# A vision tower on one core: the loop over image pairs is cut at another place, and fetched leaf rows are scaled on ScalarE and added in by TensorE

## The chip, the cores and the metric

The kernel runs on one core of a Trainium2 chip. The metric is the device time of one execution in microseconds (us). A core has five engines that run side by side, each with its own queue of instructions that it works through in order: TensorE (PE, matmuls; its weight loads are recorded apart as PEld), VectorE (DVE), ScalarE (ACT), GpSimd (POOL) and SyncE (SP, which issues most transfers). They wait for each other by semaphores. Matmul results land in the accumulation banks (PSUM): here two for `out_acc`, four for `hid_ps`, two for `front`.

## What is computed

64 images are cut into 196 patches each and embedded (768 to 256). One attention block and one feed-forward block of eight binary trees follow, both on layer-normalised input:

```python
h = _L0_tok_ref(x, L0_tok_W, L0_tok_b)
h = h + _L0_attn_ref(_layernorm(h, axis=-1), ...)
h = h + _L0_ffn_ref(_layernorm(h, axis=-1), L0_ffn_W_in, L0_ffn_b_in, L0_ffn_W_out)
```

In the feed-forward block each of the eight trees has 127 inner nodes and 128 leaves. A token walks down seven steps, by the sign of each node's logit, and only the nodes on its path count:

```python
logits = x @ W_in.T + b_in
decisions = (logits > 0)
acts = silu(logits)
...
masked = acts * stop_gradient(dmap)
out = masked.reshape(B, WIDTH) @ W_out.T
```

Matrices are in float32; the kernel splits each operand into a high and a low part and runs three matmuls per product (`product`): high by low, low by high, high by high.

## The kernel before

A unit is two images (T = 392 tokens); there are 32. Tokens stand in four groups of 98 where they lie on partitions. For each unit the work is: `embed` (six pieces of 128 inputs, split by `x_high` on ScalarE and `x_low` on VectorE), a normalisation (`turn_h` turns h so that tokens lie on partitions, `norm_stats` and `norm_moments` on VectorE, `norm_roots` on GpSimd, `norm_apply` on ScalarE, `turn_xn` and `turn_normed` back), the attention (`make_base`, `make_v`, `make_u`, `scores`, `mix`, `project_o`, with their VectorE and ScalarE parts), a second normalisation (`turn_h`, the same chain, `turn_ffn_x`), and the eight trees.

For a tree t: `tree_logits` into `hid_ps`; `decisions` (VectorE) gives the signs; `silu_tree` (ScalarE) the activations; `tree_visits` finds by one matmul which nodes are on the path; `mask` (VectorE) zeroes the others; `hid_high` (ScalarE) and `hid_low` (VectorE) split the result; `tree_out` adds it into `out_acc`. Trees 4 to 7 have both halves, inner nodes and leaves, done that way. In trees 0 to 3 only the inner nodes are; a token reaches just one leaf of them, which is fetched: `find_leaf` (TensorE) and `leaf_number` (ScalarE) give its number, `fetch_rows` (GpSimd, four indirect transfers a tree) brings the leaf's input and output weights, 513 numbers a token, into `leaf_rows`; `leaf_dots` (VectorE) gives its logit, `leaf_silu` (ScalarE) the activation. Then `leaf_add` on VectorE multiplies the output weights by it and adds them into `leaf_sum`, `turn_leaf_sum` turns the sum of all four trees on TensorE into `hid_ps`, `leaf_keep` adds it to `h_kept`, and `final` adds `out_acc`.

The order on each engine is written out by hand in a function `body(i, n)`, once per engine: trees of unit i are laced into embedding and attention of unit n = i + 1. The 32 units take 33 bodies; 30 of them are one hardware loop. The first and second are written out, since weights are still loaded and split there (`late_splits` on GpSimd, pieces 0 to 13). `embed`, both normalisations and the attention share the two `front` banks; `hid_ps` belongs to the trees. GpSimd also turns the key by its position (`rotate_k`, lines 332 to 335), VectorE the query (`rotate_q`, the same lines). Eight row slots hold two trees' rows: the fetch for tree s waits for `leaf_added` of tree s - 2.

Lines to know: 1124, 1125 and 1126 are the three matmuls of `product`; 1152 `turn_h`; 1159 the turning back; 1338 `find_leaf`; 1350 `turn_leaf_sum`; 984 and 982 `leaf_add`; 993 `leaf_keep`; 948 `mask`; 793 every low part and 503 every high part; 462 and 464 `fetch_rows`.

Of the kernel before, what the change touches and what calls it, by code (L numbers as in the profile page):

```python
# [32 lines left out]
P = 128  # L33
# [30 lines left out]
ROW_SLOTS = 2 * GATHERED  # L64
# [12 lines left out]
HALVES = halves_before(TREES)  # L77

# [32 lines left out]
def vit_tower(nc, x, cols, tok_w, uv_w, o_w, in_w, out_w, rel, rope, anc, ident_in, out):  # L111
    ctx = ExitStack()
    with ctx:
# [48 lines left out]
        leaf_sum = sb("leaf_sum", [HALF, GROUPS, D], F32)  # L162
# [24 lines left out]
        leaf_in_raw = leaf_x[:, 0:GATHERED * D].rearrange("p (s m n) -> p s m n", s=GATHERED, m=DC)  # L187
# [46 lines left out]
        dotted, leaf_active, leaf_added = sem("dotted"), sem("leaf_active"), sem("leaf_added")  # L234
        leaf_turned, leaf_kept, held_ok = sem("leaf_turned"), sem("leaf_kept"), sem("held_ok")
# [57 lines left out]
        def late_parts(n, part):  # L293
# [6 lines left out]
            if LATE_PARTS[n] == 1:  # L300
# [4 lines left out]
                for row, leaf, step, rows in LEAF_RUNS]  # L305

# [34 lines left out]
        def _(sp):  # L341
# [49 lines left out]
            for t in range(GATHERED):  # L391
                sp.dma_start(leaf_in_raw[:, t], in_w[:, t, :, P:2 * P]).then_inc(raw_rows_in, 16)
                sp.dma_start(leaf_rows[:, t, ROW_IN:ROW], out_w[:, t, 1]).then_inc(raw_rows_in, 16)
# [10 lines left out]
            load_x(1, range(XRING, XC))  # L404
            load_late(range(LATE_EARLY, PIECES))
            load_x(2, range(XRING))
            store(0)
            with sp.Fori(1, UNITS - 2) as i:
                load_x(i + 1, range(XRING, XC))
                load_x(i + 2, range(XRING))  # L410
                store(i)
            load_x(UNITS - 1, range(XRING, XC))
            store(UNITS - 2)
# [5 lines left out]
        def _(pool):  # L419
# [24 lines left out]
            def rotate_k(n):  # L444
                if n is None:
                    return
                if first(n):
                    pool.wait_ge(tables_in, TABLE_DMAS * 16)
                rotate(pool, n, 1, k_step)

            def fetch_rows(i, s):

                if i is None:
                    return
                if first(i) and s == 0:
                    pool.wait_ge(table_ok, GATHERED * 16)
                pool.wait_ge(leaf_at_ok, GATHERED * i + s + 1)
                if GROUPS * (s + 1) > ROW_SLOTS or not first(i):
                    pool.wait_ge(leaf_added, GROUPS * (GATHERED * i + s + 1) - ROW_SLOTS)
                if s > 0 or not first(i):  # L460
                    pool.wait_ge(held_ok, GATHERED * i + s)
                pool.tensor_tensor(held[:, :], minus_half[:, 0:1], minus_half[:, 0:1], ALU.mult).then_inc(held_ok, 1)  # L462
                for g in range(GROUPS):
                    pool.indirect_dma_start(  # L464
                        row_slot(s, g), None, table,
                        bass.IndirectOffsetOnAxis(ap=leaf_at[:, s, g:g + 1], axis=0),
                        element_offset=s * P * ROW).then_inc(row_landed(i, s, g)[0], 16)

            def late_splits(i, k):

                if i is None:
                    split_late(LATE_SPLITS[0][k])
                elif first(i):
                    split_late(LATE_SPLITS[1][k])

            def body(i, n):
                fetch_rows(i, 0)
                norm_roots(n, 0)
                late_splits(i, 0)
                late_splits(i, 1)  # L480
                fetch_rows(i, 1)
                late_splits(i, 2)
                fetch_rows(i, 2)
                rotate_k(n)
                late_splits(i, 3)
                fetch_rows(i, 3)
                late_splits(i, 4)
                norm_roots(n, 1)
# [1041 lines left out]
```

## Time and profile before

| | before |
|---|---|
| median of 3 runs | 2260.17 us (2259.42 to 2260.37) |
| profiled execution | 2260.14 us, of which its span 2258.3 |
| TensorE busy | 2050.4 us, 91% of the span |
| VectorE busy | 1830.8 us, 81% |
| ScalarE busy | 1222.5 us, 54% |
| GpSimd busy | 858.6 us, 38% |
| mean granted TensorE clock | 0.977 of full |

GpSimd's share is mostly the 512 indirect transfers of the rows. The span runs from the first to the last instruction. Busy shares are means over the whole span; a matmul is recorded from its start to its modelled end, and the next one starts well before, so TensorE's busy time says little of how fast it works. The distance between starts does. The waits of an engine are listed with the instruction that ended them.

### The profile page before, as it was taken

What the parts mean: (1) busy time and instruction counts of PE and PEld (TensorE: products, weight loads), DVE (VectorE), ACT (ScalarE), POOL (GpSimd) and SP (SyncE); (2) the same over time, 40 slices, a digit from 0 to 9 for tenths busy, and PEclk for the clock granted to TensorE, in tenths of its full rate; (3) what the DMA queues carried; (4) which work ended last, traced back from release to release, by engine and by line L of the source; (5) the groups of instructions that cost most, each with busy time, mean ns of one, the idle gap of its engine ahead of it and who ended that gap; (6) DMA issues with size and microseconds to landing.
All of it is one profiled execution on the core that took longest, in us unless ns stands there. A gap on an engine that the chain in (4) does not pass through costs nothing.

```text
span 2258.3 us, 40669 instructions
## 1 busy us (share of the span) xinstructions
PE 2050.4 (91%) x12488; PEld 1870.5 (83%) x12488; DVE 1830.8 (81%) x4658; ACT 1222.5 (54%) x2573; POOL 858.6 (38%) x1001
## 2 busy tenths in 40 slices
PE   6789999999999999999999999999999999999997
PEld 5688888888888888888888888888888888888886
DVE  4578788888888888878888878888888888788886
ACT  5345655555655555555556555556555556555553
POOL 3554443234433234432334432344432344332343
PEclk8889999999999999999999999999999999999999
DMA  5222322212322212322223221223222223222122
GB/s 143 67 68 69 86 72 78 64 54 75 85 71 72 67 53 78 85 71 61 70 54 85 82 74 57 64 64 85 76 78 59 60 68 85 71 73 70 51 67 72
DMA packets 81987, 162.96 MB, mean 72 GB/s; under 512 B 17102, under 2 KB 48048, under 8 KB 81968
## 3 DMA queue, kind: packets, MB, share of 16 engines
q0 software_dynamic: 40960, 103.02, 16.8%
q1 hardware_dynamic: 41008, 59.71, 8.9%
q8 instruction: 9, 0.15, 0.0%
q14 instruction: 10, 0.08, 0.0%
HBM read 148.76 MB, written 13.90 MB: 72 GB/s over the span
## 4 chain that ended last, share of the span: by engine, by line
issue 36%; PE 24%; DVE 16%; POOL 11%; ACT 11%; DMA 1%; ACTq 0%; DVEq 0%; POOLq 0%; SPq 0%
POOL leaf_rows L464 6%; PE front L1124 4%; PE front L1126 4%; PE front L1125 4%; ACT leaf_x L542 3%; POOL inv_root L436 3%; DVE leaf_sum L984 2%; PE front L1159 2%; PE hid_ps L1124 2%; DVE tok_major L333 2%; DVE v_lo L793 2%; POOL held L462 2%; PE hid_ps L1125 2%; PE hid_ps L1126 2%; DVE stats L810 2%
## 5 line engine op out<-in xcount | busy, mean ns | idle before, releaser
L464 POOL DMA_INDIRECT leaf_rows<-leaf_table,leaf_at x512 | 514.1, 1004 | 167.3 <-issue 167.3
L436 POOL TENSOR_TENSOR inv_root<-to_root,minus_half 98x8 f32<-98x8 f32 x64 | 118.5, 1852 | 733.3 <-DVE to_root L833 620.5
L1124 PE MATMUL hid_ps<-ffn_x,in_lo 128*128 128x392 f32 x768 | 283.5, 369 | 59.4 <-DVE ffn_x L793 44.6
L503 ACT ACTIVATE hid_hi<-hid 128x392 fp32r<-128x392 f32 (+1 forms) x256 | 177.0, 692 | 253.1 <-PE out_acc L1126 206.5
L1124 PE MATMUL out_acc<-hid_hi,outw_lo 128*128 128x392 f32 x768 | 296.9, 387 | 0.6 <-DVE hid_lo L793 0.6
L1125 PE MATMUL out_acc<-hid_lo,outw_hi 128*128 128x392 f32 x768 | 269.9, 351 | 0.0
L1126 PE MATMUL out_acc<-hid_hi,outw_hi 128*128 128x392 f32 x768 | 268.2, 349 | 0.0
L1125 PE MATMUL hid_ps<-ffn_x,in_hi 128*128 128x392 f32 x768 | 264.9, 345 | 0.0
L1126 PE MATMUL hid_ps<-ffn_x,in_hi 128*128 128x392 f32 x768 | 263.3, 343 | 0.0
L932 DVE TENSOR_SCALAR decide<-hid_ps,col 128x392 bf16<-128x392 f32 x256 | 159.2, 622 | 83.0 <-PE hid_ps L1126 83.0
L462 POOL TENSOR_TENSOR held<-minus_half 98x1 f32<-98x1 f32 x128 | 57.9, 453 | 435.5 <-ACT leaf_at L673 317.4
L793 DVE TENSOR_TENSOR hid_lo<-hid,hid_hi 128x392 fp32r<-128x392 f32 (+1 forms) x256 | 195.4, 764 | 21.5 <-ACT hid_hi L503 21.5
L1124 PEld LDWEIGHTS hid_ps<-ffn_x,in_lo 128*128 128x128 f32 x768 | 148.7, 194 | 69.6 <-DVE ffn_x L793 50.7
L948 DVE SCALAR_TENSOR_TENSOR hid<-hid_ps,hid 128x392 f32<-128x392 f32 x384 | 200.3, 556 | 0.0
L967 DVE CUSTOM_DVE_ANT_0 leaf_rows<-leaf_rows,leaf_x 98x257 f32<-98x257 f32 x512 | 189.9, 427 | 2.2 <-DMA leaf_rows<-leaf_table,leaf_at 2.1
L655 ACT ACTIVATE hid<-hid_ps,col 128x392 f32<-128x392 f32 x256 | 149.3, 584 | 57.6 <-DVE decide L932 57.5
L984 DVE SCALAR_TENSOR_TENSOR leaf_sum<-leaf_rows,leaf_act,leaf_sum 98x256 f32<-98x256 f32 x384 | 160.0, 479 | 0.3 <-ACT leaf_act L681 0.3
L793 DVE TENSOR_TENSOR x_lo<-x_raw,x_hi 128x392 fp32r<-128x392 f32 x192 | 105.6, 564 | 63.6 <-ACT x_hi L503 63.1
L1124 PE MATMUL front<-kern_parts,v_lo 98*128 98x196 f32 x512 | 142.4, 278 | 13.0 <-DVE kern_parts L793 13.0
L1124 PEld LDWEIGHTS out_acc<-hid_hi,outw_lo 128*128 128x128 f32 x768 | 150.1, 195 | 1.4 <-DVE hid_lo L793 1.2
L1125 PEld LDWEIGHTS out_acc<-hid_lo,outw_hi 128*128 128x128 f32 x768 | 151.1, 197 | 0.0
L1126 PEld LDWEIGHTS out_acc<-hid_hi,outw_hi 128*128 128x128 f32 x768 | 150.4, 196 | 0.0
(143 smaller groups left out, 5775.9 us busy)
## 6 DMA issues: line engine op xcount, KB each, us to landing
x_raw<-x SPq DMA_DIRECT2D x192, 196.0 KB, 2.5
out<-out_stage SPq DMA_DIRECT2D x32, 392.0 KB, 2.4
leaf_rows<-leaf_table,leaf_at POOLq DMA_INDIRECT x512, 3.4
leaf_table<-leaf_rows SPq DMA_DIRECT2D x4, 256.5 KB, 4.3
out_stage<-in_w SPq DMA_DIRECT2D x4, 256.0 KB, 2.9
tok_major<-tok_w SPq DMA_DIRECT2D x3, 256.0 KB, 4.3
late_raw<-out_w SPq DMA_DIRECT2D x6, 128.0 KB
u<-uv_w SPq DMA_DIRECT2D x1, 576.0 KB, 4.2
```

The costliest lines, as they stand in the source:

```text
L436: pool.tensor_tensor(inv_root[:, 0:size], to_root[:, 0:size], minus_half[:, 0:size], ALU.pow).then_inc(roots_ok, 1)
L464: pool.indirect_dma_start(row_slot(s, g), None, table, bass.IndirectOffsetOnAxis(ap=leaf_at[:, s, g:g + 1], axis=0), element_offset=s * P ...
L503: act.activation(out, src, ACT.Copy).then_inc(done, 1)
L655: act.activation(hid_t[:, t % 2, b], hid_ps[:, t % 2, b, 0:T], ACT.Silu, bias=bias).then_inc(activated, 1)
L793: dve.tensor_tensor(out, src, hi.bitcast(F32), ALU.subtract).then_inc(done, 1)
L932: dve.tensor_scalar(decide[:, t % 2], hid_ps[:, t % 2, 0, 0:T], c(COL_B_IN + 2 * t), 0.0, ALU.add, ALU.is_gt).then_inc(decided, 1)
L948: dve.scalar_tensor_tensor(hid_t[:, t % 2, b], hid_ps[:, t % 2, 1, 0:T], VISITED[b], hid_t[:, t % 2, b], ALU.is_ge, ALU.mult).then_inc(mas ...
L967: dve.tensor_tensor_reduce(w, w, normed2[:, g], 1.0, 0.0, ALU.mult, ALU.add, leaf_logit[:, s, g:g + 1]).then_inc(dotted, 1)
L984: dve.scalar_tensor_tensor(leaf_sum[:, g], w, act, leaf_sum[:, g], ALU.mult, ALU.add).then_inc(leaf_added, 1)
L1124: pe.matmul(out, w[1], x_parts[0], start=start, stop=False)
L1125: pe.matmul(out, w[0], x_parts[1], start=False, stop=False)
L1126: return pe.matmul(out, w[0], x_parts[0], start=False, stop=stop)
```

## The change

The change has four parts.

First, the rows. `leaf_add`, `turn_leaf_sum`, `leaf_keep` and `leaf_sum` go. `scale_rows` on ScalarE multiplies the fetched output weights in place by the activation, four operations of 98 x 256 a tree; `add_rows` on TensorE turns them, eight operations a tree, and adds them straight into `out_acc`. The fetch for tree s waits for `rows_added` of tree s - 2.

Second, h after attention. `update_h` writes it to `h_kept`, `keep_h` copies it to `out_stage`, and `final` adds `out_acc` to that.

Third, the embedding goes into two `hid_ps` banks instead of `front`, so `embed` and `copy_h` wait for the trees and no longer for `front`.

Fourth, the loop. A body now holds four units, `body(p, i, n, nx)`: the last trees' work of p = i - 1, u to projection of i and then its first trees, embedding up to v of n, and splits of the input of nx. The key is turned on VectorE (`rotate_qk`). The loop has 28 turns, with four bodies ahead of it and three behind.

```diff
+            def scale_rows(i, s):
...
+                act.wait_ge(leaf_active, GATHERED * i + s + 1)
+                for g in range(GROUPS):
+                    w = row_slot(s, g)[:, ROW_IN:ROW]
+                    act.activation(w, w, ACT.Copy, scale=leaf_act[:, s, g:g + 1]).then_inc(rows_scaled, 1)
...
-            def turn_leaf_sum(i):
...
-                pe.wait_ge(leaf_added, GROUPS * GATHERED * (i + 1))
-                pe.wait_ge(masked, HALVES * i + halves_before(TREES - 1))
+            def add_rows(i, s):
...
+                pe.wait_ge(rows_scaled, GROUPS * (GATHERED * i + s + 1))
                 for m in range(DC):
                     for g in range(GROUPS):
-                        last = pe.transpose(hid_ps[:, 0, m, g * HALF:(g + 1) * HALF],
-                                            leaf_sum[:, g, m * P:(m + 1) * P], ident[0:HALF, 0:HALF])
-                last.then_inc(leaf_turned, 1)
+                        at = slice(ROW_IN + m * P, ROW_IN + (m + 1) * P)
+                        last = pe.matmul(out_acc[:, m, g * HALF:(g + 1) * HALF], row_slot(s, g)[:, at],
+                                         ident[0:HALF, 0:HALF], start=False, stop=False, is_transpose=True)
+                last.then_inc(rows_added, 1)
...
                     if GROUPS * (s + 1) > ROW_SLOTS or not first(i):
-                        pool.wait_ge(leaf_added, GROUPS * (GATHERED * i + s + 1) - ROW_SLOTS)
+                        pool.wait_ge(rows_added, GATHERED * i + s + 1 - ROW_SLOTS // GROUPS)
...
-                        act.wait_ge(h_kept_ok, n)
-                act.activation(hT[:, m], front[:, m, 0:T], ACT.Identity,
+                        act.wait_ge(h_updated, 2 * n)
+                act.activation(hT[:, m], hid_ps[:, 0, m, 0:T], ACT.Identity,
...
+                elif k == 0:
+                    pe.wait_ge(masked, HALVES * (n - 2) + halves_before(TREES - 1))
...
+                    if which == 0 and not first(n):
+                        pe.wait_ge(ffn_x_lo_ok, 2 * n)
...
-                    last = product(front[:, m, 0:T], w, (x_hi[:, k % XRING], x_lo[:, k % XRING]),
+                    last = product(hid_ps[:, 0, m, 0:T], w, (x_hi[:, k % XRING], x_lo[:, k % XRING]),
...
-            def body(i, n):
-                tree_logits(i, 0, 0)
+            def body(p, i, n, nx):
+                make_u(i, 0)
...
-            body(None, 0)
-            body(0, 1)
-            with pe.Fori(1, UNITS - 1) as i:
-                body(i, i + 1)
-            body(UNITS - 1, None)
+            body(None, None, None, 0)
+            body(None, None, 0, 1)
+            body(None, 0, 1, 2)
+            body(0, 1, 2, 3)
+            with pe.Fori(2, UNITS - 2) as i:
+                body(i - 1, i, i + 1, i + 2)
+            body(UNITS - 3, UNITS - 2, UNITS - 1, None)
+            body(UNITS - 2, UNITS - 1, None, None)
+            body(UNITS - 1, None, None, None)
```

TensorE before, round the end of the loop: the turning of the second normalisation (leaf_x) and the first logits of tree 0 (in_lo), which need ffn_x. `REGISTER_ALU` and `ISA` rows are waits and counters.

```order
L1126 MATMUL out_acc<-hid_hi,outw_hi 128x392
L1180 REGISTER_ALU
L1159 MATMUL front<-ident,leaf_x 128x98 x8
L1445 REGISTER_ALU
L1445 COMPARE_AND_BRANCH
L1124 MATMUL hid_ps<-ffn_x,in_lo 128x392
```

TensorE after, at the same turning (its line is now 1184, `product` is 1142 to 1144, `turn_h` 1177). The twelve output matmuls of tree 5 are shown from the first product of each half:

```order
L1144 MATMUL hid_ps<-x_hi,tok_hi 128x392
L1374 ISA
L1378 MATMUL out_acc<-ident,leaf_rows 128x98 x8
L1205 REGISTER_ALU
L1184 MATMUL front<-ident,leaf_x 128x98 x8
L1142 MATMUL out_acc<-hid_hi,outw_lo 128x392
...
L1337 MATMUL hid_ps<-decide,toward 128x392
L1142 MATMUL out_acc<-hid_hi,outw_lo 128x392
...
L1177 MATMUL front<-ident,hT 98x128 x8
L1310 ISA
L1312 ISA
L1142 MATMUL hid_ps<-ffn_x,in_lo 128x392
```

Between the turning and the first logits there are now twelve output matmuls, one visit and the turning of the next unit's h; ahead of it there are the embedding and one group of rows.

TensorE before, where the second `find_leaf` of a unit stands (leaf_steps), behind the logits of tree 3:

```order
L1124 MATMUL hid_ps<-ffn_x,in_lo 128x392
L1125 MATMUL hid_ps<-ffn_x,in_hi 128x392
L1126 MATMUL hid_ps<-ffn_x,in_hi 128x392
L1333 REGISTER_ALU
L1338 MATMUL hid_ps<-leaf_steps,taken 98x1 x4
L1305 REGISTER_ALU
L1311 MATMUL hid_ps<-decide,toward 128x392
```

TensorE after, from the rows of tree 3 of the unit ahead to the second `find_leaf`:

```order
L1378 MATMUL out_acc<-ident,leaf_rows 128x98 x8
L1366 MATMUL hid_ps<-leaf_steps,taken 98x1 x4
L1330 REGISTER_ALU
L1337 MATMUL hid_ps<-decide,toward 128x392
L1142 MATMUL out_acc<-hid_hi,outw_lo 128x392
...
L1312 REGISTER_ALU
L1142 MATMUL hid_ps<-ffn_x,in_lo 128x392
...
L1366 MATMUL hid_ps<-leaf_steps,taken 98x1 x4
```

The second `find_leaf` now has six output matmuls of the unit ahead and the logits of tree 3 between itself and the first one.

## Rows read from the trace of the kernel before

**Rows 1.** Stretches: us, busy (x count) of PE, PEld, DVE, ACT, POOL, PEclk, DMA

```profile
980.55:1049.61 69.06, 64.05 (x390) 58.71 (x390) 56.99 (x146) 38.01 (x80) 25.33 (x28) 0.98 0.25 70
1049.61:1117.26 67.65, 62.63 (x390) 57.11 (x391) 56.83 (x146) 37.90 (x80) 25.34 (x28) 1.00 0.25 71
...
69.88:160.12 90.24, 74.67 (x390) 67.68 (x390) 59.93 (x145) 38.40 (x80) 59.05 (x108) 0.85 0.26 73
2209.76:2258.30 48.54, 34.41 (x184) 30.43 (x184) 33.67 (x85) 14.58 (x31) 18.16 (x20) 0.93 0.29 83
```

**Rows 2.** Waits of TensorE, whole span: line <- releaser: total, times, longest us

```profile
PE hid_ps L1338 <- DVE hid L948: 63.0, 32, 2.1
PE hid_ps L1124 <- DVE ffn_x L793: 44.6, 32, 1.4
PE front L1159 <- DVE xn L793: 20.7, 32, 0.7
PE front L1124 <- DVE kern_parts L793: 13.0, 31, 0.9
PE front L1159 <- ACT leaf_x L542: 11.7, 31, 5.3
PE hid_ps L1124 <- POOL in_lo L428: 10.8, 4, 4.2
PE front L1124 <- ACT v_full L589: 8.8, 32, 1.3
```

**Rows 3.** Timeline of TensorE, one period: start, us, what [idle before <- releaser]

```profile
1049.61 0.89 PE L1159 MATMUL front<-ident,leaf_x 98*128 98x98 f32 x8 [0.22 <-ACT leaf_x L542]
1051.91 0.44 PE L1124 MATMUL hid_ps<-ffn_x,in_lo 128*128 128x392 f32 x1 [1.40 <-DVE ffn_x L793]
...
1067.97 0.34 PE L1338 MATMUL hid_ps<-leaf_steps,taken 128*98 128x1 bf16 x4 [2.00 <-DVE hid L948]
```

**Rows 4.** Stretches behind find_leaf, in a longer and a quiet period (columns as rows 1)

```profile
999.20:1002.40 3.20, 3.20 (x14) 3.20 (x14) 2.88 (x11) 3.18 (x9) 2.33 (x4) 0.53 0.12 19
...
1068.20:1071.40 3.20, 3.20 (x22) 3.20 (x21) 2.80 (x11) 3.20 (x9) 2.32 (x5) 1.00 0.08 12
```

**Rows 5.** TensorE: timeline at the turning of leaf_sum, matmuls, and its line's durations

```profile
1044.26 0.84 PE L1350 MATMUL hid_ps<-ident,leaf_sum 98*128 98x98 f32 x8
...
1044.88 0.42 PE L1124 MATMUL out_acc<-hid_hi,outw_lo 128*128 128x392 f32 x1
...
1045.14 0.34 PE L1125 MATMUL out_acc<-hid_lo,outw_hi 128*128 128x392 f32 x1
...
1045.32 0.34 PE L1126 MATMUL out_acc<-hid_hi,outw_hi 128*128 128x392 f32 x1
...
L1350 PE MATMUL hid_ps<-ident,leaf_sum x256: 245/247/303, 154.7 to 2249.7; 98*128 98x98 f32 x128
```

**Rows 6.** VectorE: forms in a period (count, busy, mean ns); rotation's durations min/median/max

```profile
L984 DVE SCALAR_TENSOR_TENSOR leaf_sum<-leaf_rows,leaf_act,leaf_sum 98x256 f32<-98x256 f32 x12 | 5.0, 479 | 0.0
...
L332 DVE TENSOR_TENSOR tok_major<-tok_major,rope_t x32: 560/1286/1287, 39.2 to 2173.2; 128x392 f32<-128x392 f32 x32
```

**Rows 7.** ScalarE: make_xn in a period (count, busy, mean ns)

```profile
L552 ACT ACTIVATE tok_major<-tok_major,xn_scale 98x256 f32<-98x256 f32 x4 | 1.7, 514 | 0.0
```

**Rows 8.** Timeline of TensorE and VectorE, turning of h to the second mask

```profile
1062.42 1.08 PE L1152 MATMUL front<-ident,hT 128*98 128x128 f32 x8
...
1063.11 1.43 DVE L810 BATCH_NORM_STATS2 stats<-front 98x6 f32<-98x256 f32 x4
...
1067.36 0.56 DVE L948 SCALAR_TENSOR_TENSOR hid<-hid_ps,hid 128x392 f32<-128x392 f32 x1
```

**Rows 9.** Timeline of TensorE: h turned for the second normalisation

```profile
1041.22 1.04 PE L1152 MATMUL front<-ident,hT 128*98 128x128 f32 x8
```

**Rows 10.** Timeline of GpSimd, the fetch for one tree

```profile
1057.34 0.19 POOL L462 TENSOR_TENSOR held<-minus_half 98x1 f32<-98x1 f32 x1 [9.82 <-ACT leaf_at L673]
...
1062.10 0.97 POOL L464 DMA_INDIRECT leaf_rows<-leaf_table,leaf_at  x1 [0.30 <-issue]
```

More of the change, by code:

```diff
@@ L442, in norm_roots, with fetch_rows @@
                                        ALU.mult).then_inc(xn_scale_ok, 1)
[L444 to L451, printed above, removed]
+            def fetch_rows(i, s, g):
                 if i is None:
                     return
[L455 to L458, printed above, removed]
-                    pool.wait_ge(leaf_added, GROUPS * (GATHERED * i + s + 1) - ROW_SLOTS)
[L460 to L467, printed above, removed]
@@ L649, in silu_tree @@
                     act.wait_ge(decided, TREES * i + t + 1)
-                if t >= 2 and b == halves(t) - 1:
+                if b == halves(t) - 1 and (t >= 2 or not first(i)):
                     act.wait_ge(hid_lo_ok, TREES * i + t - 1)
+                elif first(i) and t == 0:
+                    act.wait_ge(rows_turned, GATHERED)
                 if first(i) and t == GATHERED and b == 1:
@@ L661, in hid_high @@
                 act.wait_ge(masked, HALVES * i + halves_before(t + 1))
-                if t >= 2:
+                if t >= 2 or not first(i):
                     act.wait_ge(tree_added, 2 * (TREES * i + t - 1))
@@ L718, in body @@
                 norm_apply(n, 0, 2)
+                leaf_number(i, 0)
+                silu_tree(i, 2, 0)
                 norm_apply(n, 0, 3)
@@ L723, in body @@
                 make_xn(n, 3)
-                leaf_silu(i, 0)
+                leaf_number(i, 1)
+                hid_high(i, 1)
                 xn_high(n, 0)
                 xn_high(n, 1)
-                hid_high(i, 3)
-                silu_tree(i, 4, 1)
+                leaf_number(i, 2)
+                hid_high(i, 2)
+                silu_tree(i, 3, 0)
+                x_high(nx, 0)
                 silu_base(n)
@@ L917, in update_h @@
                 dve.wait_ge(projected, 2 * n + m + 1)
-                dve.tensor_tensor(hT[:, m], front[:, BANK_O[m], 0:T], hT[:, m],
+                if m == 0 and not first(n):
+                    dve.wait_ge(h_kept_ok, n)
+                dve.tensor_tensor(h_kept[:, m], front[:, BANK_O[m], 0:T], hT[:, m],
                                   ALU.add).then_inc(h_updated, 1)
@@ L930, in decisions @@
                     return
+                if t >= 2 or not first(i):
+                    if (t - 2) % TREES < GATHERED:
+                        dve.wait_ge(taken_ok, before(gathered_before, i, t - 2) + 1)
+                    dve.wait_ge(visits_ready, TREES * i + t - 1)
                 dve.wait_ge(logits_ready, HALVES * i + halves_before(t) + 1)
@@ L1321, in tree_out @@
                 if m == 0:
+                    if t == 0 and not first(i):
+                        pe.wait_ge(out_ready, i)
                     pe.wait_ge(hid_lo_ok, TREES * i + t + 1)
```

491 lines of the change are left out of this document (257 added, 234 removed).

## The prediction

> **What bounds the kernel now.** I read the waits of TensorE first, then the stretches between two like points of the loop, then the timelines of the engines that release the waits. The like point is the turning of the second normalisation (leaf_x, eight turnings in a row), once per unit of two images; I call the stretch from one to the next a period. The first comes at 69.88 us, the second at 160.12, the last at 2209.76, so between the second and the last lie 30 periods in 2049.6 us, 68.32 each. Start and end are 160.12 and 48.54 [rows 1].
>
> A period is 67.65 us in the quiet form and 69.06 in the other; TensorE is busy for over nine tenths of either, VectorE for 56.8, ScalarE for 37.9 [rows 1]. The bound is thus TensorE's queue plus what it waits for, and the waits are the same in every period. By the table of waits [rows 2], divided by some 32 times, they are 2.0 us before find_leaf (for the mask of VectorE), 1.4 before the first tree's logits (for ffn_x), 0.65 between two turnings (for xn), 0.4 before mix (for kern_parts), and 0.2 and 0.2 for leaf_x and v_full: 4.87 in all. [Rows 3] show the two largest in one period. What TensorE needs when it is fed is therefore 67.65 - 4.87 = 62.8 us; matmuls start 0.178 us apart there [rows 5], although each is recorded as longer.
>
> The 1.41 us between the two forms is the clock. After the 2.0 us wait the granted clock is 0.53 over 3.2 us in the longer period and 1.00 in the same place of the next [rows 4]: the lower of the two levels, 1.2 GHz, for some 3 us. TensorE had been idle for two of the last 2.6 us in both cases. Periods of the longer form are 16 of 30 (68.32 = 67.65 + 0.67, which is about half of 1.41).
>
> **Part by part.**
> *Turnings.* turn_leaf_sum (8 turnings a unit) goes, add_rows (4 times 8) comes: 24 more. Eight of them and the restart behind cost 1044.88 - 1044.26 = 0.62 us, and the matmul behind starts its successor 0.26 later instead of 0.18, so 0.70 [rows 5]. The new ones have the same shape (98 rows turned into 128 x 98) and differ only in that they add to a bank. Three more groups are 3 x 0.70 = 2.1 us, all on TensorE and, if it is otherwise fed, all on the path. Lower bound 24 x 0.0775 = 1.9. Upper bound: each takes its full recorded 0.247 us [rows 5], 24 x 0.247 = 5.9. I take 2.1, since that is the same instruction in the same company.
>
> *VectorE.* It loses twelve adds of 0.479 (5.0 busy), four first products of the same 98 x 256, at most 0.48 each, and leaf_keep over 784 columns, at least the 0.56 of a quick pass over 392 [rows 6]: 5.0 + up to 1.9 + at least 0.6, so about 7.4 us of 56.8. It gains the key's rotation from GpSimd, three passes. The three of the query take 1.29, 1.40 and 0.57 now, because GpSimd rotates at the same time: the same pass takes 0.560 at its quickest and 1.286 in the median [rows 6]. With GpSimd out of it I take six passes at 0.56 = 3.4 us against 3.25 now, so the second rotation is nearly free; if they stayed slow it would be 3.25 more. VectorE then needs 49.5 to 53 of a period of 65: it is not the bound. The Trainium skill, "SBUF — State Buffer", on the two separate sides of SBUF, says that only one port pair, that of VectorE and GpSimd, makes engines contend, and that a VectorE pass with two inputs in SBUF can meet it. By that rule the move ends the conflict, and the trace agrees: 1.286 beside GpSimd, 0.560 without.
>
> *ScalarE.* Sixteen scalings of 98 x 256 with a scale per partition. make_xn is that operation: 0.514 each [rows 7], 16 of them 8.2 us. keep_h stays, with another source. So 46 of 65 us. It isn't a bound by sum, but it runs in order, and TensorE now waits for it four times more; that is the rival below.
>
> *The order.* What counts is how much TensorE work lies inside each chain that it used to wait for. (a) find_leaf: VectorE starts on the statistics 0.69 us after the turning of h starts (1062.42) and ends the second mask at 1067.92, 5.5 after it [rows 8]. Now the logits of tree 0, both halves of tree 6's output, two more logits and add_rows come between the turning and find_leaf(0): 30 matmuls x 0.178 = 5.3, plus 0.7 for each of two groups of turnings and 0.2 for a visit, 6.9 in all. VectorE's queue up to mask(0) is that of [rows 8] but for a split of 784 columns instead of 392, some 0.4 more: 5.9. Covered by 1.0. For find_leaf(1) VectorE adds 2.5 and TensorE 2.5: still covered. (b) ffn_x: 1.4 us of nothing becomes both halves of tree 5's output and a visit, 12 x 0.178 + 0.2 = 2.3. Covered, but copy_h(n, 1) now stands behind silu_tree on ScalarE, about 2.0 after the turning: 0.3 to spare. (c) The second norm takes 8.4 us from the turning of h [rows 9] to that of leaf_x (1049.61), which the outputs cover but for 0.22 [rows 3]. Now one half output, embed 1 to 5, the two logits of tree 7 and add_rows stand there: 6 + 30 + 12 matmuls = 8.5 and 0.7, after the turning's own 0.7: 9.9. Covered. (d) xn and kern_parts: more work stands ahead of each. Of the 4.87 I expect all but short pieces to go; I put 0.3 us a period for what is left. The restarts cost 1.0 of the 62.8 now (a wait of 1.40 makes a gap of 1.62), and I leave them in. So a period is 62.8 + 2.1 + 0.3 = 65.2. Lower bound, with no waits and their restarts gone: 62.8 - 1.0 + 1.9 = 63.7.
>
> *The clock.* No wait of 2 us is left to precede a fall, so I drop the 0.67 a period. Here one rule speaks against the change. The Trainium skill, "TensorE: Matmul & The Clock Gate", Part 4: PE-mode transpose, says that turnings do not count as TensorE activity in the way matmuls do. By it the added turnings could bring the falls back; the clock was 1.00 in the quiet period, which has six such groups of eight [rows 1], so the trace does not bear it out for groups apart from each other. It is the second rival.
>
> *GpSimd.* It fetches rows as before: 5.7 us from the first held to the end of the fourth issue [rows 10]. Fetch s now waits for rows_added, two sets back, on TensorE, in place of leaf_added on VectorE. By the place of add_rows(0), the third set can start at about 30 us of the period; it is scaled for add_rows(2) near 58: 28 us for fetch, landing, dots and scaling, which take about 14.
>
> *Start and end.* In the first full period TensorE waits 10.8 us for weights that GpSimd splits [rows 2]; pieces 6 and 7 are now split ahead of the fetches, and embed(1) fills the idle time ahead of leaf_x. I take 13 us off, between 0 and 20. At the end unit 30's last outputs (36 matmuls, 6.4 us) now lie behind the last turning, where TensorE is busy 34.4 of 48.5 [rows 1]: 1.5 more, between 0 and 6.
>
> **Sum**, against the profiled execution (span 2258.3, time 2260.14, which is the median of the runs, 2260.17): 30 x (65.2 - 68.32) = -93.6; -13; +1.5. Span 2153, time 2155.
>
> **Rivals.**
> 1. *New short waits or falls of the clock.* Handovers that I see covered by 0.3 to 1.0 us are late by a little each. With 1.5 us more a period (or one fall of the clock, 1.4) it is 66.7: 2200. For it: (b) has 0.3 to spare, and the queues are in order. Against it: VectorE has 7 us less to do.
> 2. *The rule on turnings* alone: a fall in each period, 65.2 + 1.4 = 66.6, 2197; the same place as the first.
> 3. *Slower: the rows come late.* The chain fetch, dot product, Silu, scaling now ends on TensorE, in ScalarE's queue, where norm_apply, x_high 3 to 5 and the wide splits stand behind leaf_silu(3) or around it. If dots(3) came late, the norm and then all of TensorE would come late with it, us for us. It decides from 3.5 us a period (65.2 + 3.5 = 68.7, slower than before by 0.2% over all); at 5 us it is 70.2, 2305. Against it: some 14 us to spare at the third set and 9 at the fourth.
> 4. *The turnings don't overlap* when they add to a bank: 62.8 + 5.9 + 0.3 = 69.0, 2269, slower by 0.4%.
> 5. *Better than forecast*: 63.7 and a shorter start, 2108 to 2125.
>
> **Chances.** Forecast (periods 64.4 to 66.2, 2130 to 2185) 0.60; better 0.07; rivals 1 and 2 (2185 to 2235) 0.19; within 0.2% (4.5 us, about what a measurement can tell from no change) 0.03; rivals 3 and 4, slower, 0.11. Faster is 0.86. The range 2120 to 2215 takes in the forecast, part of the better case and most of rivals 1 and 2, some 0.8.
>
> **What would show it.** Waits of TensorE: no row over 0.7 us a unit, and find_leaf and ffn_x gone from the top. TensorE busy 64 to 65 in a period of about 65; granted clock 1.00 in nearly all; VectorE near 50, ScalarE near 46. The rotation on VectorE at 0.56 for all six passes. The turnings into out_acc 0.7 for eight. Wrong if a wait for leaf_rows (ScalarE) or for h_ok stands at the top, if eight turnings take 2 us, or if the falls of the clock stay.

## The result and the profile after

The changed kernel takes 2062.34 us in the median (2060.24 to 2065.16), the kernel before 2260.1 beside it (2258.61 to 2260.96): a ratio of 0.9128, 95% interval 0.9118 to 0.9138. The forecast was 2155 with a range of 2120 to 2215. So the direction was right, and the gain is 198 us where 105 were forecast: the time lies below the range. The profiled execution has a span of 2058.6 us.

The stretches of the kernel after, cut at the same like points as [rows 1]: up to the first turning of leaf_x, to the second, one period in the middle, and the end. Columns: us, then busy (count) of PE, PEld, DVE, ACT, POOL, granted clock, DMA.

```profile
0.00:66.32 66.32, 46.26 (x251) 40.52 (x251) 35.37 (x88) 35.05 (x69) 17.88 (x30) 0.92 0.50 141
66.32:137.73 71.41, 61.81 (x370) 56.38 (x371) 52.24 (x127) 41.48 (x91) 52.04 (x105) 0.93 0.32 92
1012.15:1074.61 62.46, 62.46 (x417) 59.87 (x415) 50.23 (x131) 43.15 (x97) 22.47 (x25) 1.00 0.28 77
2008.45:2058.60 50.15, 42.12 (x253) 38.51 (x253) 29.28 (x71) 24.37 (x54) 16.97 (x20) 0.97 0.28 81
```

A period is 62.46 us, in 29 of 30 (the last is 59.4, with no next unit to embed), and TensorE is recorded busy in all of it. The two forms of before, 67.65 and 69.06, are gone, and so is the lower clock. VectorE's 50.2 and ScalarE's 43.2 leave 12 and 19 us idle. The time went so, by the two profiles: start 160.12 to 137.73, -22.4; thirty periods 2049.6 to 1870.7, -178.9; end 48.54 to 50.15, +1.6. Together -199.7, the difference of the spans.

The waits of TensorE after, longest totals of the whole span (us, times, longest), to be read against [rows 2]:

```profile
PE hid_ps L1142 <- DVE tok_lo L835: 7.5, 1, 7.5
PE hid_ps L1142 <- POOL in_lo L445: 6.2, 2, 3.9
PE front L1184 <- ACT tok_major L577: 5.1, 1, 5.1
PE hid_ps L1391 <- issue: 2.0, 1, 2.0
PE out_acc L1142 <- DVE hid_lo L835: 1.9, 2, 1.2
```

Before, six rows stood there some 32 times each. Now none comes back in each unit: all are single waits of the start and the end. The chain of waits says the same in one line:

```profile
PE 95%; POOL 2%; DVE 1%; DMA 1%; ACT 1%; issue 1%; POOLq 0%; SPq 0%; ACTq 0%; DVEq 0%
```

The prices that the prediction had put on new or moved work, in the rows after (ScalarE's scaling by its mean ns in one period; a rotation pass and the turnings by min/median/max):

```profile
L718 ACT ACTIVATE leaf_rows<-leaf_rows,leaf_act 98x256 f32<-98x256 f32 x16 | 6.8, 504 | 0.0
...
L346 DVE TENSOR_TENSOR tok_major<-tok_major,rope_t x64: 554/562/821, 35.8 to 1974.7; 128x392 f32<-128x392 f32 x64
...
L1378 PE MATMUL out_acc<-ident,leaf_rows x1024: 245/247/308, 102.3 to 2052.4; 98*128 98x98 f32 x171
```

Scaling 0.504 (0.514 from [rows 7]), the rotation 0.56 instead of 1.286 [rows 6], and a turning that adds to a bank is recorded as long as one that doesn't, 247 ns [rows 5]. These unit prices held. What didn't hold is the sum for TensorE.

### The profile page after: what moved, and what is told of

Its sections match the earlier page's. It is cut to its first block, busy times and chain, and to the rows that moved or that the text cites. A ratio compares the mean times of both kernels' runs of the same rounds, so it can differ in the third digit from the quotient of the medians.

```text
span 2058.6 us, 42461 instructions
## 1 busy us (share of the span) xinstructions
PE 2018.2 (98%) x13256; PEld 1924.9 (94%) x13256; DVE 1620.9 (79%) x4210; ACT 1391.8 (68%) x3085; POOL 761.2 (37%) x905
## 4 chain that ended last, share of the span: by engine, by line
PE 95%; POOL 2%; DVE 1%; DMA 1%; ACT 1%; issue 1%; POOLq 0%; SPq 0%; ACTq 0%; DVEq 0%
PE front L1142 11%; PE front L1143 11%; PE front L1144 11%; PE hid_ps L1142 10%; PE hid_ps L1143 10%; PE hid_ps L1144 10%; PE out_acc L1142 7%; PE out_acc L1144 7%; PE out_acc L1143 7%; PE out_acc L1378 4%; PE front L1184 3%; PE front L1177 3%; PE hid_ps L1337 2%; PE hid_ps L1366 1%; DMA leaf_rows<-leaf_table,leaf_at 1%
## 5 line engine op out<-in xcount | busy, mean ns | idle before, releaser
L474 POOL DMA_INDIRECT leaf_rows<-leaf_table,leaf_at x512 | 522.2, 1020 | 167.2 <-issue 161.7
L453 POOL TENSOR_TENSOR inv_root<-to_root,minus_half 98x8 f32<-98x8 f32 x64 | 110.9, 1733 | 725.1 <-DVE to_root L885 404.0
L1142 PE MATMUL out_acc<-hid_hi,outw_lo 128*128 128x392 f32 x768 | 291.4, 379 | 2.2 <-DVE hid_lo L835 1.9
L1142 PE MATMUL hid_ps<-ffn_x,in_lo 128*128 128x392 f32 x768 | 277.8, 362 | 6.6 <-POOL in_lo L445 6.2
L1144 PE MATMUL out_acc<-hid_hi,outw_hi 128*128 128x392 f32 x768 | 262.4, 342 | 0.0
L1143 PE MATMUL out_acc<-hid_lo,outw_hi 128*128 128x392 f32 x768 | 262.4, 342 | 0.0
L718 ACT ACTIVATE leaf_rows<-leaf_rows,leaf_act 98x256 f32<-98x256 f32 x512 | 217.6, 504 | 0.1
L473 POOL TENSOR_TENSOR held<-minus_half 98x1 f32<-98x1 f32 x128 | 44.2, 345 | 361.8 <-issue 302.3
L1144 PEld LDWEIGHTS out_acc<-hid_hi,outw_hi 128*128 128x128 f32 x768 | 144.9, 189 | 0.0
L1143 PEld LDWEIGHTS hid_ps<-ffn_x,in_hi 128*128 128x128 f32 x768 | 144.8, 189 | 0.0
```

The lines of the kernel that those rows point to most:

```text
L453: pool.tensor_tensor(inv_root[:, 0:size], to_root[:, 0:size], minus_half[:, 0:size], ALU.pow).then_inc(roots_ok, 1)
L474: pool.indirect_dma_start(row_slot(s, g), None, table, bass.IndirectOffsetOnAxis(ap=leaf_at[:, s, g:g + 1], axis=0), element_offset=s * P ...
L718: act.activation(w, w, ACT.Copy, scale=leaf_act[:, s, g:g + 1]).then_inc(rows_scaled, 1)
L1142: pe.matmul(out, w[1], x_parts[0], start=start, stop=False)
L1143: pe.matmul(out, w[0], x_parts[1], start=False, stop=False)
L1144: return pe.matmul(out, w[0], x_parts[0], start=False, stop=stop)
```

## The experiments

All run beside the kernel before; a period is read in each one's own trace between turnings of leaf_x.

### Is TensorE's own work the bound, and what does a turning cost?

```diff
-                for m in range(DC):
+                for m in (0, 1, 0, 1):
```

> The changed kernel, with every turning of a leaf row group issued twice (64 instead of 32 a period; the rows are added twice, so the computation is changed there). Theory (TensorE's own issue bounds the changed kernel, a turning costs its issue distance of 0.078 us): a period goes from 62.46 to about 65.0 us, the time from 2062 to about 2141, granted clock 1.00 in every period, no TensorE wait. Rival 1 (turnings don't count as activity, so the clock falls behind longer rows of them): a fall of 1.4 us or more in a period, about 66.4, 2185. Rival 2 (turnings that add to a bank don't overlap): 32 x 0.25 = 8 us more a period, 2310. Rival 3 (another engine bounds the kernel): under 1 us a period more, below 2095.

Measured: 2144.25 us (ratio 0.9494, 0.9478 to 0.951), a period of 65.16, no wait of TensorE:

```profile
1054.49:1119.65 65.16, 65.16 (x449) 62.56 (x448) 50.36 (x131) 43.23 (x96) 21.26 (x25) 1.00 0.26 74
```

Thirty-two turnings cost 2.70 us, 0.084 each, and all of it is on the path. Rivals 2 and 4 of the prediction fall: with 64 turnings of rows a period instead of 32 the granted clock of the loop stays 1.00, and they overlap. The Trainium skill, "TensorE: Matmul & The Clock Gate", Part 4: PE-mode transpose, gives some 275 ns for one turning (of 128 x 128, in bf16) in a kernel and says that turnings don't count as activity in the same way. The recorded 247 ns is near its figure, but what one costs in a row of eight is 0.08 us, and laced between matmuls they brought no fall here.

```diff
-                    for g in range(GROUPS):
+                    for g in range(GROUPS if s == 0 else 1):
```

> The changed kernel, with the rows of only one of four groups turned for trees 1 to 3 (14 turnings a period instead of 32; the other groups' rows are left out of the output). Theory (TensorE bounds, nothing else is within 1.4 us): a period of 61.06 instead of 62.46, time about 2018. Rival (VectorE's or ScalarE's chains are right behind TensorE's): waits come up, a period stays above 61.8, time above 2040.

Measured: 2017.05 us (0.8933, 0.8918 to 0.8948), 60.97 us a period with no wait of TensorE. Eighteen turnings less gave 1.49 us, 0.083 each. So behind TensorE's work there is free room of at least 1.5 us a period.

### Was it VectorE's load, or the place of its work?

```diff
-                        dve.scalar_tensor_tensor(leaf_sum[:, g], w, act, leaf_sum[:, g],
+                        dve.scalar_tensor_tensor(leaf_sum[:, g, 0:1], w[:, 0:1], act, leaf_sum[:, g, 0:1],
                                                  ALU.mult, ALU.add).then_inc(leaf_added, 1)
```

> The kernel before, where VectorE's adds of the fetched rows of trees 1 to 3 touch one column instead of 256 (these rows are left out of the output): 12 operations of about 0.07 instead of 0.479 us, VectorE 4.9 us a period lighter, everything else in its place. Theory A (what took the waits away is above all the new order, the rotated loop): find_leaf still waits about 2.0 us for the mask and ffn_x 1.4, since those chains are of other operations; a period loses under 0.7 us, time above 2238. Theory B (VectorE's load made the waits): the waits shrink by half or more, a period loses 2.5 us or more, time below 2180.

Measured: 2251.96 us (0.9975, 0.9966 to 0.9985). A one-column add is not 0.07 but 0.212 us, so VectorE got 3.2 us a period lighter, not 4.9. The add's durations (min/median/max), and TensorE's waits, which hardly moved:

```profile
L984 DVE SCALAR_TENSOR_TENSOR leaf_sum<-leaf_rows,leaf_act,leaf_sum x384: 204/212/400, 119.9 to 2235.6; 98x1 f32<-98x1 f32 x192
...
PE hid_ps L1338 <- DVE hid L948: 63.2, 33, 2.1
PE hid_ps L1124 <- DVE ffn_x L793: 44.6, 32, 1.4
PE front L1159 <- DVE xn L793: 20.7, 32, 0.7
```

The three large rows of [rows 2] stand as they did; only those for leaf_x and kern_parts, 0.6 us a period, went. That is theory A's picture: taking load off VectorE in the old order is worth a quarter of a per cent of the time. The clock hides a part, though. Twenty-eight of the thirty periods have a fall here (68.2 us) and two have none (66.7); in the kernel before 14 have one. Between periods without a fall the lighter VectorE is worth 67.65 - 66.7 = 0.95 us, more than the 0.7 that theory A allowed and little beside the 5.2 us between 67.65 and 62.46. Why the falls came more often was not followed up.

```diff
                 fetch_rows(i, 2)
-                rotate_k(n)
...
                 if first(n):
                     dve.wait_ge(tables_in, TABLE_DMAS * 16)
+                rotate(dve, n, 1, k_step)
```

> The kernel before, with the key's rotation moved from GpSimd to VectorE, ahead of the query's. Theory (VectorE and GpSimd slow each other): all six passes of a period take 0.56 us, 3.4 together instead of 3.25 for three, so VectorE's load and the time stay within 0.3 us a period, 2251 to 2270; the second half of the query comes no later. Rival (the slow passes have another reason): each pass still takes up to 1.29, VectorE is 3 to 4 us longer a period, the waits for xn and kern_parts grow, time 2300 or more.

Measured: 2255.22 us (0.9984, 0.9974 to 0.9993). All passes are quick:

```profile
L332 DVE TENSOR_TENSOR tok_major<-tok_major,rope_t x64: 553/561/568, 37.7 to 2169.0; 128x392 f32<-128x392 f32 x64
```

As expected, six passes on VectorE alone cost about what three do beside GpSimd, and the time hardly moves. Here too the clock takes part: every one of the thirty periods has a fall, and six have two (67.9 and 69.4 us), 36 falls against 14 before. A fall costs 1.4 to 1.5 us, so a period without one would be about 66.5 (an estimate), 1.1 less than before; the row for kern_parts, 0.4 us, is gone. And 22 of the 36 falls stand behind the wait of 2.0 us, but 14 behind that for ffn_x, of 1.3 to 1.4 us. One of them, as two rows of the timeline and the stretch of the fall (columns as in [rows 1], granted clock 0.50):

```profile
1112.01 0.89 PE L1159 MATMUL front<-ident,leaf_x 98*128 98x98 f32 x8 [0.22 <-ACT leaf_x L541]
1114.31 0.55 PE L1124 MATMUL hid_ps<-ffn_x,in_lo 128*128 128x392 f32 x1 [1.40 <-DVE ffn_x L792]
...
1114.50:1117.91 3.41, 3.41 (x11) 3.41 (x11) 2.14 (x4) 1.66 (x4) 0.00 (x0) 0.50 0.46 140
```

The counterpart in the changed kernel puts the key back on GpSimd, behind the fetch for tree 1:

```diff
                 fetch_rows(i, 1, 3)
+                if n is not None:
...
+                    rotate(pool, n, 1, k_step)
                 late_splits(i, n, 3)
...
-                rotate_qk(n, 1)
```

> The changed kernel, with the key's rotation back on GpSimd, behind the fetch for tree 1. Theory (VectorE isn't near its bound in the new loop, so where the key is turned doesn't matter): passes that meet are slower (1.29 instead of 0.56), but a period stays within 0.2 us of 62.46, time 2058 to 2068. Rival (the move was needed): GpSimd holds back the fetch for tree 2 or VectorE's chains are late, TensorE waits, a period 63 or more, time 2080 or more.

Measured: 2063.29 us (0.9135, 0.912 to 0.915), a period of 62.46 to the hundredth. VectorE's passes are slow again:

```profile
L346 POOL TENSOR_TENSOR tok_major<-tok_major,rope_t x32: 1012/1042/1147, 35.5 to 1974.7; 128x392 f32<-128x392 f32 x32
L346 DVE TENSOR_TENSOR tok_major<-tok_major,rope_t x32: 823/1885/2006, 36.7 to 1977.2; 128x392 f32<-128x392 f32 x32
```

A pass of 0.56 takes 1.89 in the median, and in the loop TensorE waits for nothing. GpSimd's passes of this line take 1.04, as before (1.03); that it is slowed as well no run shows. The move of the key is neither a gain nor a loss in this order.

### The move of the rows, undone in the new order

ScalarE scales tree 0's rows into a sum, VectorE multiplies and adds the rows of trees 1 to 3 where it idles, and TensorE turns one sum into `out_acc`. Everything else is the changed kernel: tree 0's product stays on ScalarE, and the sum goes straight into `out_acc`. The fetches wait for the adds (that of the third set for tree 0's scaling).

```diff
             def scale_rows(i, s):
...
-                    act.activation(w, w, ACT.Copy, scale=leaf_act[:, s, g:g + 1]).then_inc(rows_scaled, 1)
+                    act.activation(leaf_sum[:, g], w, ACT.Copy,
+                                   scale=leaf_act[:, s, g:g + 1]).then_inc(rows_scaled, 1)
...
+            def leaf_add(i, s, gs):
...
+                for g in gs:
+                    dve.scalar_tensor_tensor(leaf_sum[:, g], row_slot(s, g)[:, ROW_IN:ROW], leaf_act[:, s, g:g + 1],
+                                             leaf_sum[:, g], ALU.mult, ALU.add).then_inc(leaf_added, 1)
...
+                leaf_add(i, 1, (0,))
                 mask(i, 4)
+                leaf_add(i, 1, (1,))
...
                 update_h(n, 0)
+                leaf_add(i, 2, (0, 1, 2))
...
                 hid_low(i, 6)
+                leaf_add(i, 3, (0, 1, 2, 3))
                 ffn_x_low(n, 0)
...
-                pe.wait_ge(rows_scaled, GROUPS * (GATHERED * i + s + 1))
+                pe.wait_ge(leaf_added, 12 * (i + 1))
...
-                add_rows(p, 1)
...
-                add_rows(p, 2)
...
-                add_rows(i, 0)
```

> The rotated loop with the old way of the rows: ScalarE scales the rows of tree 0 into a sum, VectorE multiplies and adds those of trees 1 to 3 (twelve operations of 0.479 us, placed where it idles), and TensorE turns only the sum, 8 turnings a period instead of 32, into the output banks. Theory (TensorE's own issue bounds the changed kernel and the move of the rows to it was a cost of 1.9 us a period, paid for nothing that VectorE needed): a period of 60.6 instead of 62.46, time 2003 to 2010. Rival (VectorE's relief by the row move is what keeps the waits away; it goes from 50.2 to 55 busy of 61): new waits for mask, hid_low or xn, a period of 62.5 or more, time 2062 or more.

Measured: 2015.33 us (0.8921, 0.8906 to 0.8935), faster than the changed kernel by 47 us. One period:

```profile
991.51:1052.12 60.61, 60.61 (x392) 57.60 (x391) 54.60 (x144) 38.44 (x84) 23.28 (x25) 1.00 0.27 80
```

This is the cleanest number of the study. From one turning to the next TensorE has the same 390 matmuls as before, as many of each kind (the stretch counts 392, with two of the period ahead), and does them in 60.61 us instead of 67.65, with no wait. VectorE is busy for 54.6 of 60.6, more than in the changed kernel, and TensorE doesn't wait for it. So the rows on TensorE give nothing of the gain in the loop and cost 62.46 - 60.61 = 1.85 us a period. The gain comes from the rest of the change: I put it down to the new order, but the banks of the embedding, the path of h and tree 0's product on ScalarE came with it, and no run took these apart. The period is the theory's 60.6; the time is 5 us above its 2003 to 2010, for the reason given below.

A version between the two keeps tree 0's own turnings and sums the other three (16 turnings a period):

```diff
+                if s == 0:
+                    pe.wait_ge(rows_scaled, 8 * i + 4)
+                else:
+                    pe.wait_ge(leaf_added, 8 * (i + 1))
...
-                add_rows(p, 1)
...
-                add_rows(p, 2)
```

> As v1, but tree 0's rows are still turned for themselves and ScalarE scales those of tree 1 into the sum; VectorE adds those of trees 2 and 3 (eight operations, 3.8 us). 16 turnings a period instead of 32. Theory: a period of 61.2, time 2022 to 2026; it is the better of the two if VectorE has no room for twelve adds. Rival: waits take the gain, 2050 or more.

Measured: 2021.84 us (0.8955, 0.894 to 0.897), a period of 61.05: 1.41 us for sixteen turnings. It lies 0.15 us a period below the theory's 61.2 (and 0.2 us below its 2022 to 2026), and above the version with one sum.

The version with one sum gained 54.8 us in its thirty periods against the changed kernel, but lost 5.2 at the start (142.97 against 137.73) and 6.4 at the end, where one row of the changed kernel has grown from 1.9 to 7.0:

```profile
PE out_acc L1169 <- DVE hid_lo L842: 7.0, 2, 5.1
```

With no next unit TensorE has little to lace in, VectorE is what it waits for, and the adds stand in VectorE's queue. So units 0 and 31 were given the changed kernel's way:

```diff
+        def solo(n):
+            return isinstance(n, int) and n in (0, UNITS - 1)
...
+                if i is None or solo(i):
+                    return
...
+                        rows = row_slot(s, g)[:, at] if solo(i) else leaf_sum[:, g, m * P:(m + 1) * P]
```

> As v1 for units 1 to 30; the first and the last unit, whose work lies where VectorE is what TensorE waits for, keep the changed kernel's way: all their rows scaled by ScalarE and turned by TensorE. Theory (v1 loses 5.2 us at the start and 7 at the end against the changed kernel, since VectorE has the adds there while TensorE idles): a period of 60.61, start and end as in the changed kernel, about 2003. Rival (the losses at the ends come from the neighbouring units' adds): 2010 to 2015.

Measured: 2008.27 us (0.8891, 0.8876 to 0.8906), the fastest here, 54 us below the changed kernel. The end fell by 7.7 us (to 48.83), as the theory has it; the start only by 2.15 (to 140.82). The time lies between what the theory (2003) and the rival (2010 to 2015) had. The trace doesn't bear out the rival's reason, the adds of the neighbouring units: TensorE's waits up to the second turning went back from 34.7 to 28.7 us, as low as in the changed kernel (29.1). What differs is the granted clock between the first two turnings, 0.89 here and 0.93 in both others.

### What does a wait cost?

The prediction had deducted the recorded waits from a period and left 62.8 us as TensorE's need. The run with one sum needs 60.61 for the same matmuls, so 2.17 us more than the recorded waits had gone with them. These four runs put one wait back into the changed kernel and move it.

```diff
                 turn_ffn_x(i, 1)
+                if i is not None:
+                    pe.wait_ge(ffn_x_lo_ok, 2 * (i + 1))
                 tree_out(p, 5, 0)
```

> The changed kernel, in which TensorE waits for ffn_x of the unit right behind its turning of leaf_x, ahead of the outputs of tree 5 that now cover that wait; nothing else is moved. It recreates one wait of the kernel before, by the trace some 1.4 to 2.0 us long. Theory (a wait costs TensorE more than its recorded idle time, about 0.3 us more each, for the restart behind it): a period grows by the recorded wait plus 0.2 to 0.4, so 64.1 to 64.9 instead of 62.46, time 2115 to 2140; granted clock 1.00 where the wait is below 2 us. Rival (restarts cost nothing beyond the wait, the low sum has another cause): a period grows by the recorded wait alone.

Measured: 2116.47 us (0.9373, 0.9357 to 0.9389). A period is 64.11, 1.65 more, with this at its head (start, us, what, idle before):

```profile
1038.08 0.84 PE L1184 MATMUL front<-ident,leaf_x 98*128 98x98 f32 x8
1040.32 0.45 PE L1142 MATMUL out_acc<-hid_hi,outw_lo 128*128 128x392 f32 x1 [1.40 <-DVE ffn_x L835]
```

and the same place of the changed kernel:

```profile
1012.17 0.84 PE L1184 MATMUL front<-ident,leaf_x 98*128 98x98 f32 x8
1012.78 0.43 PE L1142 MATMUL out_acc<-hid_hi,outw_lo 128*128 128x392 f32 x1
```

Fed, the output matmul starts 0.61 us after the turnings start, though they are recorded for 0.84: the two overlap by 0.23. With the wait it starts 2.24 after. The recorded idle time counts only from the modelled end of the turnings: 2.24 - 0.84 = 1.40. The rest, 0.23 to 0.25, is the overlap that is lost. The Trainium skill, "TensorE: Matmul & The Clock Gate", Part 2: What happens when you issue a matmul, says that the drain of one matmul overlaps the fill of the next, and the rows agree: a wait breaks that overlap, and the list of waits doesn't show it.

The second wait, added to the first:

```diff
+                if i is not None and n is not None:
+                    pe.wait_ge(xn_tm_ok, GROUPS * (n + 1))
                 find_leaf(i, 1)
```

> The kernel of e5 with a second wait of TensorE, for xn of the next unit ahead of find_leaf(1). [...] Rival (the new order keeps the clock up by itself): no falls however long the waits. Length of the second wait isn't known beforehand; below 0.3 us it tells nothing.

Measured: 2165.84 us (0.9588, 0.9572 to 0.9604), a period of 65.75: 1.64 more for a recorded 1.41, so 0.23 again. Here a matmul of 128 x 392 stands ahead of the wait, not a row of turnings: 0.16 is the overlap with it, and the group behind the wait takes 0.21 to the visit where it takes 0.165 otherwise. Two waits add up, and the clock is 1.00 in the period:

```profile
1078.69 0.34 PE L1144 MATMUL hid_ps<-ffn_x,in_hi 128*128 128x392 f32 x1
1080.45 0.34 PE L1366 MATMUL hid_ps<-leaf_steps,taken 128*98 128x1 bf16 x4 [1.41 <-ACT tok_major L577]
1080.66 0.33 PE L1337 MATMUL hid_ps<-decide,toward 128*128 128x392 bf16 x1
...
1064.66:1130.41 65.75, 62.94 (x416) 59.87 (x415) 50.40 (x131) 43.35 (x97) 22.14 (x25) 1.00 0.26 73
```

Then the first wait alone, behind six matmuls:

```diff
                 tree_out(p, 5, 0)
+                if i is not None:
+                    pe.wait_ge(ffn_x_lo_ok, 2 * (i + 1))
                 tree_visits(p, 7)
```

> As e5, but the wait for ffn_x stands six matmuls (1.16 us) later, behind the first half of tree 5's output. In e5 the instruction behind the wait starts 2.24 us after the turning of leaf_x starts; here it would start 1.77 after it without a wait, so the delay should be 0.47 us a period. Theory (what a wait costs is its recorded idle time plus the overlap that is lost, a matmul's recorded 0.34 less its distance of 0.178, 0.16): recorded idle 0.31 a period, period 62.93, time about 2077. Rival (a restart has a price of its own of 0.23 to 0.25 whatever stands ahead): recorded 0.31, period 63.0 to 63.1.

Measured: 2082.37 us (0.9218, 0.9202 to 0.9233), a period of 63.10, 0.64 more:

```profile
1023.78 0.34 PE L1337 MATMUL hid_ps<-decide,toward 128*128 128x392 bf16 x1 [0.48 <-DVE ffn_x L835]
```

The period is at the upper edge of the rival's 63.0 to 63.1 and above the theory's 62.93, but both had counted on a recorded wait of 0.31, and it is 0.48: TensorE goes on 2.42 us after the turning's start, where it did so after 2.24 in the run with the wait at the head. Why is open. The part beyond the record is 0.16, which is the 0.34 - 0.178 of a matmul, as the theory has it and not 0.23 to 0.25.

And behind the visit as well:

```diff
                 tree_out(p, 5, 0)
                 tree_visits(p, 7)
+                if i is not None:
+                    pe.wait_ge(ffn_x_lo_ok, 2 * (i + 1))
```

> As e9, with the wait one matmul later still, behind the visit of tree 7. Theory: the delay is 0.25 to 0.43 us and the recorded idle time only 0 to 0.15 a period, since it lies mostly under the recorded length of the instruction ahead: a period of 62.7 to 62.9 with little or nothing in the table of waits. This would show that a late handover can cost time that the table doesn't list. Rival (the table of waits is complete): the period grows by no more than what the table lists.

Measured: 2074.89 us (0.9182, 0.9167 to 0.9197), a period of 62.85, 0.39 more, 12 us of the time, and the list of waits has no row for it:

```profile
1021.70 0.34 PE L1337 MATMUL hid_ps<-decide,toward 128*128 128x392 bf16 x1
1022.16 0.45 PE L1142 MATMUL out_acc<-hid_hi,outw_lo 128*128 128x392 f32 x1
1022.46 0.34 PE L1143 MATMUL out_acc<-hid_lo,outw_hi 128*128 128x392 f32 x1
```

The same three in the changed kernel:

```profile
1013.94 0.34 PE L1337 MATMUL hid_ps<-decide,toward 128*128 128x392 bf16 x1
1013.98 0.48 PE L1142 MATMUL out_acc<-hid_hi,outw_lo 128*128 128x392 f32 x1
1014.30 0.34 PE L1143 MATMUL out_acc<-hid_lo,outw_hi 128*128 128x392 f32 x1
```

The starts are 0.46 and 0.30 apart instead of 0.04 and 0.32. Of the delay, 0.12 us is idle time between the visit's recorded end (1022.04) and the next start, a gap too short for the list; the rest lies under the visit's recorded length. The rival, that the list of waits is complete, falls.

The kernel before has the same sign. In the period of [rows 3] the six recorded waits hide some 1.1 us beyond their length, by the distance of the starts around them. Four more places have a late start and no listed wait, together some 0.7. One is the turning of h, the start of which is 0.43 after the matmul's where 0.18 is usual:

```profile
1061.81 0.34 PE L1125 MATMUL hid_ps<-ffn_x,in_hi 128*128 128x392 f32 x1
1061.99 0.34 PE L1126 MATMUL hid_ps<-ffn_x,in_hi 128*128 128x392 f32 x1
1062.42 0.32 PE L1152 MATMUL front<-ident,hT 128*98 128x128 f32 x1
```

That is some 1.9 of the 2.17. The remaining 0.3 is scattered and was not followed up.

## Why the prediction was right, and where it failed

**The bound** was read rightly: TensorE's queue plus what it waits for. Doubling and thinning the turnings moved the time by their own price, and nothing else came up.

**The step that failed is the sum of the period**, in its first term: "What TensorE needs when it is fed is therefore 67.65 - 4.87 = 62.8 us", with "The restarts cost 1.0 of the 62.8 now ... and I leave them in". Fed, it needs 60.61. The term was too large by 2.17: idle time was deducted as listed, while the overlap lost at each wait and the handovers too short to be listed were taken for work. I had seen them (a wait of 1.40 makes a gap of 1.62), sized them at 1.0 from the listed waits alone, and then kept them as a cost that stays when the waits go. Even the lower bound, 63.7, was above the truth for this reason. The two smaller terms were on the high side too: turnings 2.1 forecast, 1.85 measured; new short waits 0.3 forecast, none there. 2.17 + 0.25 + 0.3 = 2.7 is the distance from 65.2 to 62.46; with the last period of 59.4 it is 85 us over thirty.

**The order** came out as the working said: find_leaf, ffn_x, the second norm, xn and kern_parts are all covered. The runs that moved the wait measure (b): behind seven matmuls ffn_x is 0.39 us late. In the changed kernel the turning of h waits for it, six matmuls or 1.2 us further on, so some 0.8 us is to spare, where 0.3 was forecast.

**VectorE and the key.** The forecast 49.5 came out at 50.2 and the passes at 0.56. But the step had more weight in the text than in the time: neither VectorE's relief (-0.25% in the old order, 0.95 us a period between periods without a fall) nor the key's place (62.46 either way in the new one) gave the gain. The two together in the old order were not run. **ScalarE**: 43.2, where 46 were forecast. Sixteen scalings of 0.504 overlap one another and add only 6.8 us of busy time; I had added their durations. The rest I didn't take apart.

**The turnings** were priced right within 0.25 us, and the prediction rightly booked them as a cost. What it didn't ask is whether the change as a whole would do without them. It does, by 54 us.

**The clock.** No fall is left in the loop, as forecast. The reason given, that no wait of 2 us is left to precede one, was too simple. The trace of before has 14 falls in the thirty periods and not 16, 13 behind the wait of 2.0 and one behind that for ffn_x, of 1.32; with the key on VectorE in the old order 14 of 36 stand behind the wait for ffn_x; and in the new loop the same wait of 1.40, alone or with a second 13.5 us on, brought none. So the length of the wait doesn't decide by itself, and that the waits made the falls is supported, not shown. A wait of 2.0 us was not put back into the new loop.

**The start** was -22.4 instead of -13. TensorE's recorded waits up to the second turning fell from 43.4 to 29.1 us, -14.3, which is near the forecast. The reasons were met in part: the wait for weights fell from 10.8 to 6.2 us, and that for leaf_x, 5.3, went. The other 8 us I put down to the clock and lost overlap: the granted mean rose from 0.86 (up to the first turning) and 0.85 [rows 1] to 0.92 and 0.93. I had put no price on a low clock at the start. This part is read from the two profiles alone, and some of it is chance: the run with doubled turnings has the same instructions on TensorE up to the first turning and took 69.85 us for them at a granted mean of 0.83, the changed kernel 66.32 at 0.92. **The end**, +1.6 for +1.5, held.

**The rivals.** New waits, the rule on turnings, late rows and turnings that don't overlap: none occurred. The case "better than forecast" had 2108 as its best and 0.07; the time is 46 us below that. The range failed with the period's term, since all its bounds were built on the same 62.8. (By the prediction's own sum the third rival, with 3.5 us a period, gives no change in the time rather than 0.2%.)

## What to carry to other kernels

To find what an engine needs when fed, don't take the listed waits from its time: add up the distances between starts in stretches where it is fed, for each kind of instruction, and compare. The difference to the real stretch is what a better order can give, and it was 1.4 times the listed waits here (7.0 us for a listed 4.9). When a change has two parts and one lifts another engine's load onto the bounding engine, ask after each success whether that part is still needed: with the new order VectorE had room for its adds, and giving them back (but for the first and last unit) was worth another 2.6%.

## What I had not expected of the hardware

A handover that is late by 0.39 us in each period has no row in the list of waits: the recorded length of the instruction ahead covers most of it, and the 0.12 us of idle time left is too short for the list. A listed wait costs 0.16 to 0.25 us more than it says: 0.16 ahead of the visit, 0.23 ahead of find_leaf, 0.25 behind a row of turnings. In the loop of one kernel the clock fell behind a wait of 1.40 us for ffn_x, and in that of another, with a wait as long for the same thing, it never fell. And an operation of 98 x 1 on VectorE takes 0.212 us where one of 98 x 256 takes 0.479: so some 0.2 us of either doesn't come from the amount of data.
